# Eight-core transformer block: scaling of queries and keys moved to GpSimd in the windowed-attention layers, with reordered parts

### What is the reference?

```python
def attn_layer(x, Wqkv, qs, ksc, Wo):
    q, k, v = jnp.split(x @ Wqkv, 3, -1)     # 16 heads of 64
    q = l2norm(q) * qs; k = l2norm(k) * ksc
    q = q * cos * scale + rotate_half(q) * sin * scale
    k = k * cos * inv + rotate_half(k) * sin * inv
    out = local_attention(q, k, v)           # windows of 32, look back one
    return out @ Wo
def ffn_layer(x, g, bln, W1, b1, W2, b2):
    xn = (x - mu) / jnp.sqrt(var + 1e-05) * g + bln
    a, gate = jnp.split(xn @ W1 + b1, 2, -1)
    return a * gelu(gate) @ W2 + b2
for i in range(6):
    x = attn_layer(shift_tokens(x), ...) + x
    x = ffn_layer(shift_tokens(x), ...) + x
```

### What was edited?

The two scalings are issued by GpSimd behind its additions. The two steps of the first guess of the root become one. `ss`, `rr` and `xm` have two buffers, used by turns. The feed-forward layers' order of instructions is new on all four engines, for both kinds of cores; what runs ahead, inside the layer before, is now written out as `opening()`. Of the new orders only those of `first_part` on VectorE and TensorE are shown, and GpSimd's two.

```diff
+def rsqrt_once(dve, y, x):
+    return dve.tensor_scalar(y.bitcast(I32), x.bitcast(I32), -0.5, 1596981248.0, ALU.mult, ALU.add)
...
-        ss, rr, tn = sb("ss", [P, NSS]), sb("rr", [P, NSS]), sb("tn", [P, NSS])
+        ss, rr = sb("ss", [P, 2, NSS]), sb("rr", [P, 2, NSS])
+        tn = sb("tn", [P, NSS])
-        xm, xn, xnT = sb("xm", [P, P]), sb("xn", [P, P]), sb("xnT", [P, P])
+        xm, xn, xnT = sb("xm", [P, 2, P]), sb("xn", [P, P]), sb("xnT", [P, P])
...
+                def scale_q(n):
+                    pool.wait_ge(s["q_summed"], i[n] + 1)
+                    pool.tensor_tensor(heads(qc[:]), heads(qc[:]), wide(rr[:, n % 2, 0:HEADS]), ALU.mult)\
+                        .then_inc(s["q_scaled"], 1)
+                def scale_k(n):
+                    pool.wait_ge(s["k_summed"], n + 1)
+                    pool.tensor_tensor(heads(kc[:]), heads(kc[:]), wide(rr[:, n % 2, HEADS:2 * HEADS]), ALU.mult)\
+                        .then_inc(s["k_scaled"], 1)
...
-                def scale_k(n):
-                    dve.wait_ge(s["k_summed"], n + 1)
-                    dve.tensor_tensor(heads(kc[:]), heads(kc[:]), wide(rr[:, HEADS:2 * HEADS]), ALU.mult)\
-                        .then_inc(s["k_scaled"], 1)
```

```diff
 GpSimd, first_part(n)
-    add_q(n + 1, 1); add_k(n + 1, 0); add_k(n + 1, 1); refine(n + 1)
-    add_q(n + 2, 0)
+    scale_q(n + 1); add_k(n + 1, 0); add_k(n + 1, 1); scale_k(n + 1)
+    add_q(n + 2, 0); add_q(n + 2, 1); refine(n + 2)
 GpSimd, second_part(n)
-    add_q(n + 1, 0); add_q(n + 1, 1); refine(n + 1)
-    add_k(n + 1, 0); add_k(n + 1, 1)
+    refine(n + 1); scale_q(n + 1); scale_k(n + 1)
+    add_q(n + 2, 0); add_k(n + 2, 0); add_q(n + 2, 1); add_k(n + 2, 1)
 VectorE, first_part(n)
-    output(n - 1); roots_done; scale_k(n + 1); add(n - 3); divide(n, 1)
-    normalize_x(n - 2); scale_q(n + 1); norm_x(n - 1); tables(n + 2)
-    rotate_q(n + 2, 0); rotate_q(n + 2, 1); maxima(n + 1, 0); norm_q(n + 2)
-    rotate_k(n + 2, 0); rotate_k(n + 2, 1); norm_k(n + 2); roots_floor
-    maxima(n + 1, 1); roots_shift; roots_guess; add_up(n + 1, 0); add_up(n + 1, 1)
-    gated(n - 2); invert(n + 1); divide(n + 1, 0)
+    add(n - 3); divide(n - 1, 1); maxima(n, 1); add_up(n, 0)
+    normalize_x(n - 2); add_up(n, 1); tables_q(n + 2)
+    rotate_q(n + 2, 0); rotate_q(n + 2, 1); norm_q(n + 2); output(n - 1)
+    tables_k(n + 2); rotate_k(n + 2, 0); norm_x(n - 1); norm_k(n + 2)
+    invert(n); roots_floor(n + 2); divide(n, 0); roots_guess(n + 2)
+    rotate_k(n + 2, 1); gated(n - 2); maxima(n + 1, 0)
 TensorE, first_part(n)
-    gate(n - 3); turn_p(n, 0); output(n - 1); project_v(n + 1, 0); linear(n - 3)
-    values(n, 0); turn_p(n, 1); project_v(n + 1, 1); narrow(n - 3); values(n, 1)
-    turn_xf(n - 1); turn_o(n, 0); turn_k(n + 1, 0); turn_k(n + 1, 1)
-    project_q(n + 2, 0); turn_o(n, 1); turn_q(n + 1, 0); turn_q(n + 1, 1)
-    project_q(n + 2, 1); scores(n + 1, 0); scores(n + 1, 1); project_k(n + 2, 0)
-    turn_xn(n - 2); project_k(n + 2, 1)
+    project_k(n + 1, 0); project_k(n + 1, 1); turn_xf(n - 2); gate(n - 3)
+    values(n - 1, 0); project_v(n + 1, 0); turn_k(n, 1); scores(n, 0); linear(n - 3)
+    values(n - 1, 1); project_v(n + 1, 1); narrow(n - 3); scores(n, 1)
+    turn_o(n - 1, 0); turn_p(n, 0); turn_o(n - 1, 1); turn_q(n + 1, 0)
+    project_q(n + 2, 0); project_q(n + 2, 1); turn_xn(n - 2); turn_q(n + 1, 1)
+    output(n - 1); turn_p(n, 1); turn_k(n + 1, 0)
```

More of the change, by code:

```diff
@@ L1607, in first_part, with second_part @@
                         add_k(n + 1, 1)
-                    if real(n + 1) or whole(n - 2):
-                        refine(sums(plan, n + 1, n - 2), n + 1 + 1)
+                        scale_k(n + 1)
+                    if n + 1 == 0:
+                        clear_v2()
                     if whole(n + 2):
                         add_q(n + 2, 0)
-                    if n == -1:
-                        clear_v2()
[L1615 to L1627, removed]
+                        add_q(n + 2, 1)
+                    if rooted(n + 2):
+                        refine(n + 2)
+                def second_part(n):
+                    if rooted(n + 1):
+                        refine(n + 1)
+                    if whole(n + 1):
+                        scale_q(n + 1)
+                    if real(n + 1):
+                        scale_k(n + 1)
+                    if n + 1 == 0:
+                        clear_v2()
+                    if whole(n + 2):
+                        add_q(n + 2, 0)
+                    if real(n + 2):
+                        add_k(n + 2, 0)
+                    if whole(n + 2):
+                        add_q(n + 2, 1)
+                    if real(n + 2):
+                        add_k(n + 2, 1)
+                for n in range(-2, N + 4):
                     (second_part if plan.first else first_part)(n)
@@ L1637, in follow, with square @@
                 at = counting(plan)
-                def square(a, h, ready, rotated, dst, done):
-                    if h == 0:
-                        act.wait_ge(*at(rotated, a, 0))
+                def square(a, h, ready, rotated, normed, dst, done):
+                    if a > 0:
+                        act.wait_ge(s[normed], a)
+                    if plan.first or h == 0:
+                        act.wait_ge(*at(rotated, a, h))
                     else:
@@ L1715, in first_part @@
                 def first_part(n):
+                    if whole(n - 1):
+                        take_oT(n - 1, 1)
                     if whole(n):
+                        exps(n, 1)
                         take_p(n, 0)
-                        exps(n, 1)
+                    if whole(n + 2) and n + 2 > 0:
+                        square_q(n + 2, 1)
+                    if whole(n + 1):
+                        take_qT(n + 1, 1)
+                    if whole(n + 2) and n + 2 > 0:
+                        square_q(n + 2, 0)
+                    if whole(n + 1):
+                        take_qT(n + 1, 0)
+                    if whole(n - 2):
+                        take_xn(n - 2)
+                    if whole(n):
                         take_p(n, 1)
                     if real(n + 1):
[L1721 to L1725, removed]
-                        take_kT(n + 1, 0)
[L1727 to L1740, removed]
+                        take_kT(n + 1, 0)
+                    if real(n + 2) and n + 2 > 0:
                         square_k(n + 2, 1)
@@ L1745, in first_part @@
                         weights(n - 2)
+                    if real(n + 1):
+                        take_kT(n + 1, 1)
+                    if real(n + 2):
+                        take_v(n + 2, 0)
+                    if whole(n + 1):
+                        exps(n + 1, 0)
+                    if real(n + 2):
+                        take_v(n + 2, 1)
+                    if whole(n):
+                        take_oT(n, 0)
                 def second_part(n):
                     if whole(n):
-                        take_p(n, 1)
+                        exps(n, 0)
                     if real(n + 1):
                         take_v(n + 1, 0)
-                        take_v(n + 1, 1)
+                    if whole(n):
+                        take_p(n, 0)
+                    if whole(n + 1):
+                        take_qT(n + 1, 1)
+                    if whole(n + 2) and n + 2 > 0:
+                        square_q(n + 2, 1)
                     if whole(n + 1):
                         take_qT(n + 1, 0)
+                    if whole(n + 2) and n + 2 > 0:
+                        square_q(n + 2, 0)
                     if whole(n):
                         take_oT(n, 1)
[L1757 to L1761, removed]
+                        take_oT(n, 0)
                     if real(n + 1):
@@ L1764, in second_part @@
                         take_kT(n + 1, 1)
-                    if real(n + 2):
+                    if real(n + 2) and n + 2 > 0:
+                        square_k(n + 2, 1)
                         square_k(n + 2, 0)
[L1767 to L1773, removed]
                     if whole(n - 1):
@@ L1777, in second_part, with opening, layers @@
                         weights(n - 1)
-                def layers(first, last=N + 6):
-                    for n in range(first, last):
+                    if whole(n + 1):
+                        exps(n + 1, 1)
+                    if real(n + 2):
+                        take_v(n + 2, 1)
+                    if whole(n + 1):
+                        take_p(n + 1, 1)
+                def opening():
+                    if plan.first:
+                        square_q(0, 1)
+                        square_q(0, 0)
+                        square_k(0, 1)
+                        square_k(0, 0)
+                    else:
+                        square_q(0, 1)
+                        square_q(0, 0)
+                        square_k(0, 1)
+                        square_k(0, 0)
+                def layers():
```

(157 more changed lines are left out.)

266 lines of the change are left out of this document (108 added, 158 removed).

### What did one profiled run look like?

How to read it: one execution, slowest core, us unless ns; L and a number is a source line. 1 busy time by engine, 2 the same in 40 slices (tenths; PEclk the granted TensorE clock), 3 DMA queues, 4 the chain that set the end, 5 groups by cost and what they waited for, 6 DMA issues and landing times.

```text
span 1010.7 us, 24239 instructions; the slowest of 8 cores (997.5 to 1010.7 us)
## 1 busy us (share of the span) xinstructions
PE 858.1 (85%) x9472; PEld 582.7 (58%) x9472; DVE 837.4 (83%) x1677; ACT 614.4 (61%) x1105; POOL 363.9 (36%) x686
## 2 busy tenths in 40 slices
PE   1778888878899656889999999999999999999974
PEld 0325666646666444556666666666666666666663
DVE  7998888048878856889999999999999899999952
ACT  1656877765455134466676667676767676767651
POOL 7063345242221416442344234423432343234310
PEclk9999999989999969999999999999999999999995
DMA  6600000000000312112223222322232223221110
GB/s 174 158 1 1 3 2 3 3 1 1 1 1 2 104 31 54 43 43 69 58 75 116 68 59 80 112 68 58 82 112 65 60 81 112 68 58 42 46 40 17
DMA packets 38214, 54.90 MB, mean 54 GB/s; under 512 B 7632, under 2 KB 20430, under 8 KB 37326
## 3 DMA queue, kind: packets, MB, share of 16 engines
q1 hardware_dynamic: 31334, 42.79, 16.1%
q10 hardware_dynamic: 6760, 10.48, 3.2%
HBM read 21.45 MB, written 0.33 MB: 22 GB/s over the span
## 4 chain that ended last, share of the span: by engine, by line
DVE 35%; PE 28%; ACT 18%; issue 14%; POOL 3%; DMA 1%; SPq 0%; ACTq 0%; DVEq 0%; POOLq 0%
PE PR L1811 4%; ACT L1685 3%; PE PS L1827 3%; ACT L1701 3%; DVE qc L2113 3%; PE pO L683 3%; PE PB L1132 3%; ACT G L1701 2%; PE pS L658 2%; DVE kc L2118 2%; DVE H L2163 2%; DVE ss L2081 2%; DVE mxh L860 2%; DVE XA L2173 2%; DVE on L2149 2%
## 5 line engine op out<-in xcount | busy, mean ns | idle before, releaser
L1811 PE MATMUL PR<-Wqkv,XA 128*128 128x512 f32 x360 | 191.0, 619 | 3.0 <-ACT sqb L1645 1.4
L1564 POOL TENSOR_TENSOR qc<-qc,t2q 128x512 f32<-128x512 f32 x60 | 75.0, 1270 | 275.6 <-DVE t2q L2065 275.5
L860 DVE TENSOR_REDUCE mxh<-pS 128x1 f32<-128x512 f32 x160 | 98.6, 682 | 10.7 <-PE pS L658 10.4
L1564 POOL TENSOR_TENSOR kc<-kc,t2k 128x512 f32<-128x512 f32 x60 | 74.7, 1265 | 66.9 <-DVE t2k L2065 66.9
L565 ACT ACTIVATE PT<-pE 128x512 f32<-128x512 f32 x160 | 82.9, 608 | 18.4 <-PE pE L671 18.2
L1910 PEld LDWEIGHTS PF<-xnT,W 128*128 128x128 f32 x360 | 45.0, 185 | 50.4 <-ACT G L1701 33.1
L1675 ACT ACTIVATE kT<-PS 64x512 f32<-64x512 f32 x120 | 71.1, 592 | 4.7 <-PE PS L1827 3.3
L1681 ACT ACTIVATE oT<-PR 128x512 f32<-128x512 f32 x60 | 35.9, 598 | 60.1 <-PE PR L1827 59.4
L1884 PE MATMUL PO<-V,TP 128*32 128x128 f32 x1920 | 66.0, 279 | 5.0 <-POOL V L1599 3.4
L1811 PEld LDWEIGHTS PR<-Wqkv,XA 128*128 128x128 f32 x360 | 55.1, 192 | 24.9 <-issue 18.5
L1910 PE MATMUL PF<-xnT,W 128*128 128x128 f32 x360 | 55.2, 291 | 13.6 <-ACT G L1701 11.0
(11 more groups left out here) (291 smaller groups left out, 2175.3 us busy)
## 6 DMA issues: line engine op xcount, KB each, us to landing
V<-V SPq DMA_DIRECT2D x180, 128.0 KB, 2.4
V<-V SPq DMA_DIRECT2D x120, 64.0 KB, 2.0
Wqkv<-in_L_ffn_Wqkv ACTq DMA_DIRECT2D x4, 1536.0 KB, 6.4
Wqkv<-in_L_ffn_Wqkv SPq DMA_DIRECT2D x2, 1536.0 KB, 8.6
Wo<-in_L_ffn_Wo ACTq DMA_DIRECT2D x4, 512.0 KB, 7.6
W<-in_L_ffn_W ACTq DMA_DIRECT2D x4, 341.0 KB
Wo<-in_L_ffn_Wo SPq DMA_DIRECT2D x2, 512.0 KB, 10.6
W<-in_L_ffn_W SPq DMA_DIRECT2D x2, 341.0 KB
```

Of the source, the lines that this page charges most:

```text
L860: dve.tensor_reduce(mxh[:, h, a:a + 1], pS[:, j % BANKS, :], AX_X, ALU.max).then_inc(s["max_done"], 1)
L1564: ins = pool.tensor_tensor(dst, dst, halves(t2[:])[:, :, e, :], ALU.add)
L1811: pe.matmul(PR[:, h, :], tile(XA, n), Wqkv[:, l % 2, c:c + 512], start=True, stop=True)\
```

### What were the times without the change?

| what | us |
|---|---|
| measured, median of 3 runs | 1014.49 (1012.17 to 1014.94) |
| the profiled execution: its own time, and its span | 1012.48, 1010.7 |
| spans of the even cores 0, 2, 4, 6 | 1008.3, 1010.7, 1009.2, 1009.7 |
| spans of the odd cores 1, 3, 5, 7 | 997.5, 1002.2, 1001.8, 1000.9 |
| busy over the span: TensorE, VectorE, ScalarE, GpSimd | 858.1, 837.4, 614.4, 363.9 |

### What did the forecast say?

VectorE and TensorE, both near their limit in a 20.0 us part, bound the kernel, with waits crossing them and ScalarE. Parts of about 19.0 us save 1.0 us times 30, 30 us: 983 us, between 964 and 1003.

### What happened to the run time?

New time over old: 0.9525, so faster.

| what | before | after |
|---|---|---|
| measured, median, us | 1013.0 | 965.5 |
| ratio after to before | | 0.9525 (0.9513 to 0.9537) |
| the profiled execution: its own time, and its span | 1012.48, 1010.7 | 965.16, 963.3 |
| spans of the even cores 0, 2, 4, 6 | 1008.3, 1010.7, 1009.2, 1009.7 | 963.3, 959.4, 961.8, 962.1 |
| spans of the odd cores 1, 3, 5, 7 | 997.5, 1002.2, 1001.8, 1000.9 | 959.8, 955.3, 952.5, 956.1 |

The kernel is 4.75% faster, about 48 us. The ratio is that of runs with the same clock on both halves of the chip, which leaves out two of the six executions of the changed kernel, 1024.6 and 1074.1 us. The slowest core is now core 0, still an even one.

A forecast was written before the change was run, and what follows sets the result against it.

The forecast's parts named there:

- The pace of a part: Even cores' feed-forward stage: 20.0 us a part, VectorE and TensorE near their limit, waits crossing both and ScalarE; about 19.0 expected.
- The work taken off VectorE: Two scalings, 1.23 and 1.22 us a part, and one 0.17 us guess step leave VectorE: 18.6 to about 16.0 us.
- The limit that TensorE sets: Of VectorE's 2.6 us, TensorE's load allows 1.2 us a part, somewhat more as matmuls overlap; 1.0 us taken.
- The factor of 30 parts: Even cores: 1.0 us gained in each of 30 parts, 30 us in all; filling and draining change little.
- GpSimd's share: GpSimd takes over the scalings at an estimated 2.5 us each; its load goes from 7.5 to some 12.6 us a part.
- The chain from the roots to the transposes: Gets about 1.3 us longer for each scaling on GpSimd, but the new orders leave a good part of a turn between.
- the forecast's way to a slower kernel: GpSimd's longer scalings and strict order delay query and key transposes; TensorE waits 0.5 us a part more: 1030 us; slower 0.11.
- Two buffers: In the feed-forward stage, two buffers uncouple the roots of neighbouring parts; no size of their own given.
- The odd cores: Ending 8 to 13 us earlier, with 27 parts, they gain 0.8 us a part, about 22 us; both kinds end near 980.

### Why was the prediction right in direction and too small in size?

The forecast was 983 us, 30 us of gain, with a range of 964 to 1003; measured were 965.5 and 48, at the low end of the range.

**The main cause.** On the even cores, which end last, one tile's work in one layer, a part, went from 20.0 to 17.9 us inside a layer, because VectorE got room and the new order used it to keep TensorE busy without a gap. In three parts TensorE was busy for 56.77 us of 60.1 before and for 53.60 of 53.60 after, with the same matmuls. Neither half did it alone in the orders tried. The old order with the scalings on GpSimd took 1024.4 us, and 1005.0 with the scalings cut to one of 16 heads; the new order with the scalings early in VectorE's turn took 1020.6, the time of its odd cores, while its even ones ended at 1004 to 1011; the kernel before takes 1013.0, the changed one 965.5. Other places for the scalings in VectorE's new order were not tried, so it is open whether one of them would give most of the gain without GpSimd.

**The pace of a part, "both engines close to their limit", with a chain of waits across them and ScalarE: right, but the forecast put no time on the chain.** In the kernel before one turn was a chain of 20.0 us: rotated keys, gelu and exponentials on ScalarE with a table load of 1.28 us ahead of each, VectorE's queue with both scalings, transposes and projection of the queries. With the scalings moved and the old order kept, VectorE's work fell by 2.3 us a part and the part got 0.35 us longer: the chain then went over roots, scaled keys on GpSimd, their transposes, four copies on ScalarE, transposes of the queries, next rotation. With the scalings cut to one of 16 heads, which takes 1.6 us off that chain, the part lost 0.4 us, and another chain of 20.0 us, again with the two table loads, took its place. The idle time of VectorE in those runs, 3 to 4 us a part, cost nothing and could buy nothing.

**The work taken off VectorE, 2.6 us a part: right.** In three parts inside a layer its busy time went from 55.26 to 47.30 us, 2.65 a part. That it mattered is shown by putting load back: two reductions of 1.21 us for each part, read by nobody, took the changed kernel to 1027.8 us (they also delayed another operation of VectorE, the multiplication that makes `xn`, to 1.24 us).

**The limit that TensorE sets: this is the step that failed, in its size.** The forecast let TensorE's busy time, read as 18.8 us a part, allow 1.2 us "at its face value, and somewhat more", and took 1.0. The busy time was no floor: the same 631 matmuls were busy for 18.9 us a part before and 17.9 after. The lines view of TensorE, core 0, over the same three parts (587.2 to 647.3 us, and 572.5 to 626.1) has the projections before,

```profile
L1811 PE MATMUL PR<-Wqkv,XA 128*128 128x512 f32 x37 | 19.6, 613 | 0.0
```

and after:

```profile
L1863 PE MATMUL PR<-Wqkv,XA 128*128 128x512 f32 x37 | 18.6, 610 | 0.0
```

As many matmuls, each as long as before, cover 1.0 us less in this line alone: their records overlap more. The gain of a part was 2.1 us inside a layer and 1.76 as a mean over a layer of five, where the forecast had 1.0. The factor of 30 parts in the forecast was too large, which hid part of this, and that is luck: only the first five layers gained, 44 us on core 0, while the sixth with the drain took 2.9 us longer and the first began 3.5 us sooner. That TensorE is the limit now, as forecast, is shown by one product more in each part: 1.2 us a part, 999.9 us.

**GpSimd's share: right that it fits, wrong in its size.** The estimate of 2.5 us a scaling came from the additions; measured are 1.90. The trace of the kernel before could have given it: ahead of these layers GpSimd multiplies a tile of 128x1024 by `rr` five times there, in 1.90 us each (line 1008). Its load rose from 7.5 us a part to 11.3 (33.75 in three parts). The Trainium skill, GPSIMD Engine Reference, section "Elementwise — side-by-side cycle accounting", gives about 2.6 cycles for each element of a two-input operation. By the clock of 1.2 GHz that it names, an estimate of 2.2 us follows for 1024 elements, and the trace, 1.90 us with one operand the same for all 64 elements of a head, lies below it.

**The chain from the roots to the transposes, "1.3 us longer for each scaling": wrong in sign for the queries, too small for the keys.** The timeline of the kernel before, core 0 (start, duration, what): the end of the guess, the scaling of the queries, their transposes.

```profile
609.41 0.18 DVE L136 TENSOR_SCALAR rr<-rr 128x33 int32<-128x33 int32 x1
...
616.27 1.22 DVE L2113 TENSOR_TENSOR qc<-qc,rr 128x1024 f32<-128x1024 f32 x1
...
617.55 1.09 PE L1827 MATMUL PS<-ident,qc 128*128 128x128 f32 x8 [0.38 <-DVE qc L2113]
```

The same three steps in the changed kernel, core 0:

```profile
609.27 0.17 DVE L138 TENSOR_SCALAR rr<-ss 128x33 int32<-128x33 int32 x1
...
612.91 1.90 POOL L1603 TENSOR_TENSOR qc<-qc,rr 128x1024 f32<-128x1024 f32 x1 [0.18 <-POOL rr L1598]
...
616.35 0.60 PE L1879 MATMUL PS<-ident,qc 128*128 128x128 f32 x4
```

From the guess to the scaled queries it took 8.1 us before (609.41 to 617.49) and takes 5.5 now (609.27 to 614.81). The slower engine delivers earlier, because VectorE's order had scale_k, add, divide and normalize_x between the finished roots and the scaling of the queries, and GpSimd's has nothing. TensorE comes to the transposes 1.5 us after the scaling ends; before, it waited for it. From the guess to the scaled keys it took 5.3 us before (609.41 to 614.70) and takes 10.0 now (609.27 to 619.26), as GpSimd scales the queries and makes two additions first; the new order has room for that too. So the forecast's way to a slower kernel, TensorE waiting longer for scalings on GpSimd, did not come about: with the scalings cut to one head in the changed kernel a part inside a layer still took 17.9 us. In the old order it did, with 20.35 us a part.

**Two buffers: no effect seen.** The forecast counted on them to uncouple neighbouring parts. With one buffer each for sums, roots and centred x the changed kernel took 964.8 us.

**The odd cores: forecast 22 us, measured 38 to 49.** They respond to the halves in another way: with the scalings moved alone they got 10 to 18 us faster, with the new order alone they ended at 1011 to 1022 us, later than before. Why was not followed up; their spans do not set the time before or after.

**On moving work between these two engines.** The Trainium skill, Perfetto Trace Analysis, section "Optimizing Scalar/DVE Operations", says that moving work from a saturated VectorE to GpSimd may make sense, and that it might not help since they share a port. Here it did not help alone, but for another reason, the chain through the engines: in the old order with moved scalings the operation that makes `xn` took 284 ns (277 before), and only a table of cosines at the start of a layer took longer, 1.34 us instead of 0.48.

### What carries over to other kernels?

Where all engines go round in a software pipeline and two of them are over 90% busy, look first for the chain that closes once a turn: taking work off an engine pays only if the order lets the others use the room, so try the offload and the new order together before dropping either. TensorE's busy time in a trace bounds its work from above; here the same matmuls went through in 1.1 us a part less. Count only the parts that run in the full pipeline; here the last layer gained nothing. A slower engine with an empty queue can deliver sooner than a faster one whose queue is full.

### What did the runs show of the hardware?

VectorE waited for GpSimd in two kinds of its operations. At the start of a layer VectorE makes the rotary tables from two tiles in SBUF. The timeline of the changed kernel, core 0:

```profile
635.28 1.91 POOL L1608 TENSOR_TENSOR kc<-kc,rr 128x1024 f32<-128x1024 f32 x1
...
636.17 1.37 DVE L2114 TENSOR_TENSOR t_cos_q<-cos_q,qk_scales 128x320 f32<-128x320 f32 x1
...
637.46 0.48 DVE L2114 TENSOR_TENSOR t_sin_q<-sin_q,qk_scales 128x320 f32<-128x320 f32 x1
...
640.60 2.50 POOL L1570 TENSOR_TENSOR qc<-qc,t2q 128x512 f32<-128x512 f32 x2 [3.41 <-DVE t2q L2135]
...
642.12 1.33 DVE L2114 TENSOR_TENSOR t_cos_k<-cos_k,qk_scales 128x320 f32<-128x320 f32 x1
```

The cosine tables take 1.37 and 1.33 us and end about 0.35 us after GpSimd's operation does; the sine tables of the same size, here with GpSimd idle, take 0.48. In the kernel before all took 0.48. The `xn` operation (a tile in SBUF times a column) took 277 ns before, and 1244 ns on average where the two added reductions moved it onto a scaling. Operations of VectorE that read PSUM (692 ns) or reduce from SBUF (678 ns) stayed as they were. With the scalings cut to one head the query's cosine table was back at 0.48 us and the first part of a layer 0.8 us shorter; the key's, which meets an addition, stayed at 1.33. The Trainium skill, SBUF — State Buffer, section "SBUF: two separate sides", calls the port that the two engines share an exclusive lock held for the whole instruction, which a VectorE operation takes when it has two SBUF inputs, against a GpSimd operation that reads SBUF, or runs in a 2-port mode; for two SBUF inputs the trace agrees, with 1.33 against 0.48 us.
